# Cross-attention on one core: the values of a batch made in its own slot, and the first feed-forward products split

### What does this kernel compute?

```python
# x, ctx: (32, 128, 128) f32; 16 heads of 64; W_fc: (512, 128), W_proj: (128, 512)
def attention(x, ctx):                        # per batch of 128 rows
    q, k, v = x @ Wq, ctx @ Wk, ctx @ Wv      # 128 x 1024 each
    dots = einsum('bhid,bhjd->bhij', q, k) * 64 ** -0.5
    dots = where(mask or causal, -FLT_MAX, dots)
    return (softmax(dots) @ v).reshape(...) @ Wo + bo
x = x + tanh(g_xattn) * attention(layernorm(x), ctx)
x = x + tanh(g_ffn) * ffn(layernorm(x))       # fake-quantised weights + LoRA, GELU between
return x
```

### What was edited?

Where the value products and the first feed-forward products stand.

- The values of batch b are made in slot b, by two jobs of that slot, and no longer a pair ahead. The six-job slots keep their order and their banks.
- Slot 0 has no four value products ahead of its jobs any more. It has six jobs, the two value products first, in the banks A0 and A1 after these are masked, then the four of queries and keys.
- Slots 30 and 31 get two value products each, in A0 and A1, ahead of attend.
- In slots 0, 30 and 31 VectorE copies both value banks ahead of the second reciprocal. In slots 30 and 31 ScalarE copies the third group of turned probabilities ahead of the second group of exponentials.
- Of the four banks of `ups(0)` two are made before slot 32 and two inside it, after the probabilities of batch 31 are turned.

```diff
 JOBS = [("qk", 0), ("qk", 1), ("v", 0), ("qk", 2), ("qk", 3), ("v", 1)]
+LAST_JOBS = [("v", 0), ("v", 1)]
+FIRST_JOBS = [("v", 0), ("v", 1), ("qk", 0), ("qk", 1), ("qk", 2), ("qk", 3)]
+def jobs_of(i, c):
+    if isinstance(i, int) and BODY * i + c == 0:
+        return FIRST_JOBS
+    return JOBS if pair_there(i, c, 1) else LAST_JOBS if there(i, c) else []
...
 # ScalarE, slot
                 if first:
-                    first_v_copy(0)
                     turn_hi(0, 1, TURN_1)
+                if there(i, c - 1) and not pair_there(i, c, 1):
+                    probT_copy(i, c - 1, 2)
                 if there(i, c):
                     exps(i, c, 1)
-                if first:
-                    first_v_copy(2)
-                if there(i, c - 1):
+                if there(i, c - 1) and pair_there(i, c, 1):
                     probT_copy(i, c - 1, 2)
-                if jobs:
-                    job(i, c, 0)
-                    job(i, c, 1)
-                if there(i, c) and not first:
+                jobs(i, c, (0, 1) if not first else (2, 3, 4, 5))
+                if there(i, c):
                     exps(i, c, 2)
-                if jobs:
-                    job(i, c, 3)
-                    job(i, c, 4)
-                if first:
-                    exps(i, c, 2)
+                jobs(i, c, (3, 4) if not first else ())
...
 # VectorE, slot
+            def values_copy(i, c, which):
+                v_copy(i, c // 2, 2 * (c % 2) + which, A[jobs_of(i, c).index(("v", which)) % 4])
-                        first_v_copy(1)
                         turn_lo(0, 1, TURN_1)
                     mask_max(i, c, 3)
                 if there(i, c + 1):
                     batch_bias(i, c + 1)
-                if first:
-                    first_v_copy(3)
...
-                if jobs:
-                    job(i, c, 2)
+                soon = first or not pair_there(i, c, 1)
                 if there(i, c):
+                    values_copy(i, c, 0)
+                    if soon:
+                        values_copy(i, c, 1)
                     inverse(i, c, 1)
                 if filler:
                     filler()
...
+                if there(i, c) and not soon:
+                    values_copy(i, c, 1)
...
 # TensorE
             def job(i, c, n):
-                kind, which = JOBS[n]
-                r, pair = c % 2, c // 2 + 1
-                if n == 0:
-                    pe.wait_ge(tlo_done, 2 * i + pair + 1)
+                (kind, which), r, b = jobs_of(i, c)[n], c % 2, 4 * i + c
+                first = isinstance(i, int) and b == 0
+                pair = c // 2 + (kind == "qk")
                 if n < 4:
-                    pe.wait_ge(masked_done, 4 * (4 * i + c) + n + 1)
+                    pe.wait_ge(masked_done, 4 * b + n + 1)
+                elif first:
+                    pe.wait_ge(v_out, n - 3)
                 else:
-                    pe.wait_ge(qk_out, FEATS * (2 * i + pair) + 4 * r + n - 3)
+                    pe.wait_ge(qk_out, FEATS * (2 * i + c // 2 + 1) + 4 * r + n - 3)
                 if kind == "qk":
+                    if which == 0:
+                        pe.wait_ge(tlo_done, 2 * i + pair + 1)
                     project_qk(i, pair, 4 * r + which, A[n % 4])
                 else:
+                    if first:
+                        pe.wait_ge(wv_lo, which + 1)
                     project_v(i, pair, 2 * r + which, A[n % 4])
...
 # TensorE, slot
-                if isinstance(i, int) and 4 * i + c == 0:
-                    for w in range(4):
-                        ...
-                        project_v(0, 0, w, FIRST_V_BANKS[w])
...
                     if not jobs:
                         project(i, c - 2, range(FEATS // 2, FEATS))
-                if jobs:
-                    for n in range(early, len(JOBS)):
+                    if not there(i, c):
+                        ups(0, range(2, CHUNKS))
+                if there(i, c):
+                    for n in range(early, len(jobs_of(i, c))):
                         job(i, c, n)
+                        if isinstance(i, int) and 4 * i + c == 0 and n == 0:
+                            turn(0, 1, TURN_1)
...
                 if b == 32:
-                    ups(0)
+                    ups(0, range(2))
```

More of the change, by code:

```diff
@@ L114, in build @@
         FIRST_BANKS = (A0, A1, A2, A3, O0, O1, T1, T0)
-        FIRST_V_BANKS = (T0, T1, O1, T0)
         TURN_1 = O0
@@ L130, in build @@
              "wprep", "wmax_turned", "wm_turned", "w1_hi_ready", "w12_ready"))
-        (c0_turned, c0_hi, c0_lo, qk0_dve, v0_act) = (
-            sem(n) for n in ("c0_turned", "c0_hi", "c0_lo", "qk0_dve", "v0_act"))
+        (c0_turned, c0_hi, c0_lo, qk0_dve) = (
+            sem(n) for n in ("c0_turned", "c0_hi", "c0_lo", "qk0_dve"))
         (scores_done, masked_done, exp_done, inv_done, prob_done, turned_done, probT_act, probT_dve,
@@ L347, in probT_copy, with jobs @@
                                ACT.Copy).then_inc(probT_act, 1)
-            def job(i, c, n):
-                kind, which = JOBS[n]
[L351 to L357, removed]
+            def jobs(i, c, some):
+                for n in some if pair_there(i, c, 1) else ():
+                    kind, which = jobs_of(i, c)[n]
+                    if kind == "qk":
+                        qk_copy(i, c // 2 + 1, 4 * (c % 2) + which, A[n % 4])
             def slot(i, c, filler=None):
-                jobs = pair_there(i, c, 1)
                 if there(i, c - 1):
@@ L561, in slot @@
                     pair_norm(i, c // 2 + 2)
-                if there(i, c - 2) and jobs:
+                if there(i, c - 2) and pair_there(i, c, 1):
                     add_y(i, c - 2)
@@ L565, in slot @@
                     probT_copy(i, c - 1, 3)
-                if there(i, c - 2) and not jobs:
+                if there(i, c - 2) and not pair_there(i, c, 1):
                     add_y(i, c - 2)
-                if jobs:
-                    job(i, c, 2)
+                soon = first or not pair_there(i, c, 1)
                 if there(i, c):
+                    values_copy(i, c, 0)
+                    if soon:
+                        values_copy(i, c, 1)
                     inverse(i, c, 1)
@@ L575, in slot @@
                     pair_stats(i, c // 2 + 2)
-                if there(i, c) and not first:
+                if there(i, c):
                     inverse(i, c, 2)
-                if jobs:
-                    job(i, c, 5)
-                if first:
-                    inverse(i, c, 2)
+                if there(i, c) and not soon:
+                    values_copy(i, c, 1)
                 if c % 2 == 1 and pair_there(i, c, 2):
@@ L830, in scores @@
                 elif pair_there(i, c - 1, 1):
-                    before, s = 2 * i + (c - 1) // 2 + 1, (c - 1) % 2
-                    pe.wait_ge(qk_out, FEATS * before + 4 * s + 4)
-                    pe.wait_ge(v_out, 4 * before + 2 * s + 2)
+                    pe.wait_ge(qk_out, FEATS * (2 * i + (c - 1) // 2 + 1) + 4 * ((c - 1) % 2) + 4)
+                    pe.wait_ge(v_out, 2 * (4 * i + c))
                 else:
+                    pe.wait_ge(v_out, 2 * (4 * i + c))
                     pe.wait_ge(masked_done, 4 * (4 * i + c))
@@ L900, in slot @@
                     scores(i, c)
-                if isinstance(i, int) and 4 * i + c == 0:
-                    for w in range(4):
[L903 to L908, removed]
-                        project_v(0, 0, w, FIRST_V_BANKS[w])
-                if isinstance(i, int) and 4 * i + c == 1:
-                    pe.wait_ge(v0_act, 2)
-                    pe.wait_ge(tlo_done, 2)
                 if there(i, c - 1):
@@ L915, in slot @@
                     turn_probs(i, c - 1, 1)
-                early = 2 if isinstance(i, int) and 4 * i + c == 1 else 0
+                early = 2 if there(i, c - 1) and not there(i, c - 2) else 0
                 for n in range(early):
@@ L931, in slot @@
                         project(i, c - 2, range(FEATS // 2, FEATS))
-                if jobs:
-                    for n in range(early, len(JOBS)):
+                    if not there(i, c):
+                        ups(0, range(2, CHUNKS))
+                if there(i, c):
+                    for n in range(early, len(jobs_of(i, c))):
                         job(i, c, n)
+                        if isinstance(i, int) and 4 * i + c == 0 and n == 0:
+                            turn(0, 1, TURN_1)
                 if c % 2 == 1 and pair_there(i, c, 2):
-                    pe.wait_ge(v_out, 4 * (2 * i + c // 2 + 1) + 2 + 1)
+                    pe.wait_ge(v_out, 2 * (4 * i + c) + 1)
                     turn(i, c // 2 + 2, A2)
@@ L1031, in turn_x, with ups @@
                 t.then_inc(f_turned, 1)
-            def ups(c):
+            def ups(c, part=range(CHUNKS)):
                 pe.wait_ge(f_lo, c + 1)
@@ L1036, in ups @@
                     pe.wait_ge(w12_ready, 2)
-                for f in range(CHUNKS):
```

(2 more changed lines are left out.)

### What does the profiler show before the change?

The page is one execution under the profiler, slowest core; times in us unless marked ns, Lnnn a source line. Parts: engine busy times, 40 slices in busy tenths (PEclk is TensorE's granted clock), DMA queues, the critical chain, the costliest instruction groups (busy, mean ns, idle before and its releaser), DMA issues.

```text
span 459.0 us, 13744 instructions
## 1 busy us (share of the span) xinstructions
PE 448.6 (98%) x4519; PEld 415.4 (90%) x4519; DVE 347.9 (76%) x1682; ACT 335.5 (73%) x1281; POOL 178.9 (39%) x189
## 2 busy tenths in 40 slices
PE   7989999999999999999999999999999998899997
PEld 7879999999999999999989999889999998799897
DVE  4888878788787878787888898877879879545541
ACT  3798777777777777777888777677777778655532
POOL 2364334443334434343434334343435445423420
PEclk9999999999999999999999999999999999999999
DMA  6920000000000000000000000000000000001012
GB/s 207 267 52 14 2 14 2 11 0 11 0 11 0 11 0 11 0 11 0 12 2 13 2 2 14 1 14 1 1 2 2 2 1 3 1 1 46 27 44 69
DMA packets 14987, 10.21 MB, mean 22 GB/s; under 512 B 2176, under 2 KB 13072, under 8 KB 14944
## 3 DMA queue, kind: packets, MB, share of 16 engines
q1 hardware_dynamic: 13712, 8.48, 6.4%
q10 hardware_dynamic: 1232, 1.18, 0.8%
HBM read 7.56 MB, written 2.10 MB: 21 GB/s over the span
## 4 chain that ended last, share of the span: by engine, by line
PE 92%; DVE 3%; ACT 3%; DMA 1%; issue 1%; SPq 0%; DVEq 0%
PE A L845 14%; PE O L875 12%; PE T L857 12%; PE O L887 12%; PE A L783 10%; PE A L785 10%; PE A L784 10%; PE T L1059 6%; ACT prob L337 2%; PE A L792 1%; DMA prob<-in_L_xattn_Wk 1%; PE A L951 1%; DVE v L474 1%; ACT probT L346 1%; PE O L1029 1%
## 5 line engine op out<-in xcount | busy, mean ns | idle before, releaser
L243 POOL TENSOR_TENSOR prob<-prob,invsum 128x512 f32<-128x512 f32 x128 | 133.4, 1046 | 222.4 <-DVE invsum L507 222.4
L337 ACT ACTIVATE prob<-prob,rowmin 128x128 f32<-128x128 f32 x512 | 198.1, 393 | 1.3 <-DVE rowmin L499 1.3
L499 DVE CUSTOM_DVE_ANT_0 prob<-A,bias 128x128 f32<-128x128 f32 x512 | 112.9, 286 | 16.2 <-PE A L845 15.3
L337 ACT ACTIVATION_READ_ACCUMULATOR prob<-prob,rowmin 128x1 f32 x512 | 99.0, 193 | 0.0
L346 ACT ACTIVATE probT<-T 128x512 f32<-128x512 f32 x64 | 37.7, 588 | 79.4 <-PE T L857 79.4
L857 PE MATMUL T<-ident,prob 128*128 128x128 f32 x512 | 68.7, 277 | 0.2 <-POOL prob L243 0.2
L845 PE MATMUL A<-qk 64*128 64x128 f32 x1024 | 65.8, 278 | 2.0 <-DVE v L474 2.0
L331 ACT ACTIVATE qk<-A 128x512 f32<-128x512 f32 x120 | 64.8, 586 | 2.6 <-PE A L785 1.9
L845 PEld LDWEIGHTS A<-qk 64*128 64x128 f32 x1024 | 59.8, 188 | 7.7 <-issue 6.3
L875 PE MATMUL O<-probT,v 128*64 128x128 f32 x1024 | 63.1, 276 | 2.6 <-ACT probT L346 2.1
L875 PEld LDWEIGHTS O<-probT,v 128*64 128x64 f32 x1024 | 55.3, 137 | 11.0 <-issue 10.9
(11 more groups left out here) (174 smaller groups left out, 742.3 us busy)
## 6 DMA issues: line engine op xcount, KB each, us to landing
C<-in_ctx SPq DMA_DIRECT2D x16, 128.0 KB, 2.1
out<-X SPq DMA_DIRECT2D x7, 256.0 KB, 2.3
Wo_sb<-in_L_xattn_Wo SPq DMA_DIRECT2D x1, 512.0 KB, 9.3
maskb<-in_mask_BxS_bf SPq DMA_DIRECT2D x1, 448.0 KB, 12.8
prob<-in_L_xattn_Wk SPq DMA_DIRECT2D x1, 256.0 KB, 4.3
prob<-in_L_xattn_Wk ACTq DMA_DIRECT2D x1, 256.0 KB, 4.4
prob<-in_L_xattn_Wq SPq DMA_DIRECT2D x1, 256.0 KB, 5.1
prob<-in_L_xattn_Wq ACTq DMA_DIRECT2D x1, 256.0 KB, 7.0
```

Source lines behind the costliest of these rows:

```text
L243: pool.tensor_tensor(pr, pr, invsum[:, c % 2, 4 * g:4 * g + 4].unsqueeze(2) .to_broadcast([P, 4, P]), ALU.mult).then_inc(prob_done, 1)
L337: e = act.activation(prob[:, c % 2, h, :], prob[:, c % 2, h, :], ACT.Exp, bias=rowmin[:, c % 2, h:h + 1], scale=-1.0, accum_out=rowsum[:, ...
L499: m = dve.tensor_tensor_reduce(prob[:, c % 2, h, :], A[g][:, n * P:n * P + P], bias[:, c % 2, :], 1.0, FMAX, ALU.add, ALU.min, rowmin[:, c ...
```

### How long did it take before?

| | before |
|---|---|
| median of 3 runs | 460.93 us (460.58 to 461.21) |
| profiled execution, its own time | 460.81 us |
| its span in the profile | 459.0 us |
| TensorE matmul busy | 448.6 us (98%) |
| VectorE / ScalarE / GpSimd busy | 347.9 / 335.5 / 178.9 us |
| TensorE share of the chain that ended last | 92% |

### What did the forecast say?

The prediction took TensorE to bound the kernel, busy for nearly the whole span. A front 1.2 us shorter and an end 0.6 us longer summed to about -0.6 us: 460.3 us, range 459.3 to 461.2.

### Faster or slower?

The kernel needs nearly the same time, 0.2% less.

| | before | after |
|---|---|---|
| median of 19 runs each | 460.9 us | 460.05 us |
| ratio, with its 95% interval | | 0.998 (0.9971 to 0.9989) |
| span of the profiled execution | 459.0 us | 458.4 us |
| TensorE matmul busy | 448.6 us | 449.3 us |

The kernel is faster by 0.85 us; the interval of the ratio puts that between 0.5 and 1.3 us. The matmul count is the same, 4519, and the busy time all but the same: what changed is when TensorE waits.

The account below looks back on a forecast made before the run.

Parts of the forecast that it names:

- The change adds and removes no matmul; what can be won is idle time alone: Whole kernel: four value products move from slot 0 to slots 30 and 31, about 2.8 us; only idle time can be won.
- TensorE waits for nothing from slot 2 to slot 29: Slots 2 to 29: TensorE, busy for nearly the whole span, was taken to have no waits there.
- The front, predicted 1.2 us shorter: Slots 0 and 1: 2.8 us of products leave, but a job starts only about 1.2 us sooner, kept through the loop.
- The second scores: Front: the second scores were estimated to start at 23.3 instead of 25.00 us.
- The job of slot 1 that started at 32.37 us: Front: this job, behind a ScalarE copy, was to start about 1.2 us sooner.
- slot 0 would hang on VectorE and ScalarE: Slot 0: the first jobs would wait for masks, the turned second pair and value copies.
- The waits of three attends at the end: Slots 30 to 32: waits of 1.17, 0.91 and 0.54 us, 2.62 together, filled by value and split feed-forward products.
- About 0.5 us of new waiting: End: about 0.5 us of new waits because batch 30's third and fourth groups come later to GpSimd and the turns.
- the late VectorE that I had named: Batch 30: value copies precede the second reciprocal and 1.94 us normalisation, so third and fourth groups come about 1.5 us later.
- The sum of the end: End: 2.8 us of products minus 2.62 of filled waits plus 0.5 of new waiting, nearly 0.6 us longer.
- The predicted sum: Whole kernel: front -1.2 us plus end +0.6 us, about -0.6 us.
- The way in which it could have ended slower: GpSimd's fixed order holds batch 0's turns, front wins 0.3 us, 1.5 us waits open at end: about 461.9 us; chance 0.10.

### Why was the prediction right, and where its terms were off?

The prediction was 460.3 us, within 459.3 to 461.2; the measured time is 460.05, against 460.9 before. The main cause of the outcome: four value products of 0.69 us each left slot 0, where TensorE stood on the path that sets the end. The front, from the scores of batch 0 to those of batch 2, fell from 22.34 to 20.99 us, and the loop kept that: from the scores of batch 2 to those of batch 30 it took 339.56 us before and 339.58 after. The end, from the scores of batch 30 to the attend of batch 31, gave back 0.74 us (25.68 to 26.42). With the front of the change alone, and no value products at the end (twelve matmuls fewer in all), the front took 20.96 us and the end 25.71, with its old waits; the kernel took 458.82 us, a ratio of 0.9961 (0.9945 to 0.9977) to before.

1. "The change adds and removes no matmul; what can be won is idle time alone": right. There are 4519 matmuls in both kernels, and the matmul busy time is 448.6 and 449.3 us; profiles of three other kernels with the same count show 448.7 to 449.4, so the 0.7 us says nothing. That TensorE waits for nothing from slot 2 to slot 29 was not quite so: twice its scores wait there for a value copy, 0.38 and 0.70 us before. Both waits are there after, 0.38 and 0.71 us, so the sum does not need them.

2. The front, predicted 1.2 us shorter, measured 1.35. Only half of the 2.8 us could stay, because TensorE without them waits elsewhere: 0.65 us for VectorE's low part of the second pair's turned rows, 0.69 us for a copy of queries and keys, 1.00 us for GpSimd, in place of 0.88 us for a value copy and 0.26 and 0.15 us for ScalarE and GpSimd. The waits grew by 1.05 us, and the busy time of the stretch fell by 2.40 us and not 2.8; the ends of matmuls are modelled, so the split between waits and busy time is rough. The second scores were estimated at 23.3 us; they started at 23.26. The job of slot 1 that started at 32.37 us behind a copy of ScalarE was to come 1.2 us sooner and started at 31.09, 1.28 us sooner. That slot 0 would hang on VectorE and ScalarE is borne out. For slot 1 I had named ScalarE; there the trace shows GpSimd first (the fourth group of batch 0 behind the gate biases and two residual additions). With these moved out of the way the stretch fell by 0.17 us only, and TensorE then waited 0.74 us for ScalarE's copy. Both hold it, at nearly the same time; that the size came so close with the first of them left out of the sum is in some measure luck.

3. The waits of three attends at the end, of 1.17, 0.91 and 0.54 us: right, all three are filled, the last by the split of the first feed-forward products. With these put back whole the 0.54 us returned and the end took 27.04 us in place of 26.42.

4. "About 0.5 us of new waiting" at the end was too little. The trace has 0.42 us inside the attend of slot 31, plus 0.29 us in the turns of batch 30's third and fourth group, which take 1.33 us where they took 1.04. That second part is the late VectorE that I had named: counted from the scores of batch 30, the third group comes to GpSimd 1.35 us later and the fourth 0.70 us later, where I had put 1.5 for both, and TensorE, at the turns from 387.92 us on, has to wait for the fourth:

```profile
384.55 1.04 POOL L253 TENSOR_TENSOR prob<-prob,invsum 128x512 f32<-128x512 f32 x1 [0.76 <-DVE invsum L503]
...
387.50 1.04 POOL L253 TENSOR_TENSOR prob<-prob,invsum 128x512 f32<-128x512 f32 x1 [0.67 <-DVE invsum L503]
```

The 0.42 us I had not seen: VectorE makes the low part of the feed-forward part's first turned rows behind the two value copies, and the second half of the attend in slot 31 writes the bank that VectorE reads there. VectorE's row in the kernel after:

```profile
390.87 1.38 DVE L472 COPY v<-A 128x512 f32<-128x512 f32 x2 [0.33 <-PE A L772]
392.17 0.17 DVE L503 RECIPROCAL invsum<-rowsum 128x4 f32<-128x4 f32 x1
392.25 0.66 DVE L706 TENSOR_TENSOR tT_lo<-O,tT_hi 128x512 fp32r<-128x512 f32 x1
```

ScalarE had the high part ready at 391.17 us, 1.1 us before VectorE came to the low part (L706); with that instruction ahead of the copies it started at 391.07 us and the wait was gone, though the end fell by 0.18 us only, to 26.24. The Trainium skill, "TensorE: Matmul & The Clock Gate", section "Architectural detail: the array is 16× 32×32, not 1× 128×128", says that VectorE's queue is strictly first in, first out; these rows agree, since the copies were waited for (0.33 us) and nothing went past them.

5. The sum of the end, predicted 0.6 us longer, measured 0.74: 2.8 of products, less 2.62 of waits, plus 0.71 of new ones is 0.89. That sum counts the waits from the ends of matmuls, which the profile models. From start to start, slot 30 became 0.15 us longer, slot 31 up to its attend 0.70, that attend 0.51, and the feed-forward products with slot 32 0.62 us shorter, which is the 0.74. So the two value products of slot 30 all but fit its wait of 1.17 us, and those of slot 31 did not fit its 0.91 (the turns of step 4 are 0.30 of its 0.70). With the end of the change alone added to the kernel before, the stretch took 26.43 us as in the whole change (26.42), so the two parts do not act on each other.

6. The predicted sum was 0.6 us less. The spans differ by 0.6, the medians by 0.85 us (0.5 to 1.3). The terms were 1.2 and 0.6 us and came out as 1.35 and 0.74: two errors of about 0.15 us that cancel, which is luck. I gave "within 0.2%" twice the chance of "faster by over 0.2%", and the measured ratio, 0.998, lies on that bound.

7. The way in which it could have ended slower, GpSimd's fixed order holding the front to a gain of 0.3 us and 1.5 us of waits at the end, was half there: GpSimd's order did open the longest wait of the front, 1.00 us, but since batch 0 reached it sooner (its fourth group started there at 28.11 us in place of 28.97) the front still gained. New waits at the end came to 0.71 us.

What stays open: whether the 0.2 us between the stretches (0.6) and the medians (0.85) is real; the interval holds both. ScalarE's earlier copy of the third group of turned probabilities in slots 30 and 31 was not tried by itself, nor was VectorE's copying of both value banks ahead of the second reciprocal. At the front the products were taken away and the order of the jobs in slot 0 changed in one step; no run parts the two.

### What carries over to other kernels?

Work moved off a busy stage is worth the shortening of that stage, not its own length: here 2.8 us of matmuls left and 1.35 us stayed, because VectorE, ScalarE and GpSimd stood close behind. Work moved into waits was not free either: it filled the waits of the engine that computes it, but its results had to be copied out by another engine, and what stood behind these copies in that engine's row came later (0.71 us of new waits for 2.62 filled). To see so small a change, cut the profile at a few fixed points and compare the stretches: between kernels alike in a stretch they agreed to 0.04 us, where the runs of one kernel scatter by over 1 us.

### What did the runs show that I had not expected?

Removing one wait next to another limit paid little, twice over: 1.00 us for GpSimd at the front gave 0.17 us when removed, because TensorE then waited for ScalarE; and 0.42 us for VectorE at the end gave 0.18, because the next slot then waited for VectorE's head copies and for GpSimd. And a stage of 28 slots repeats to 0.04 us in the profiles of seven kernels, the one before and six changed ones (339.54 to 339.58 us), while the first scores started between 13.29 and 13.97 us: most of what is left of the spans' differences beside the changes lies ahead of these.
